# Score products of a cross-attention on eight 32x64 tiles of TensorE instead of four 32x128 tiles

**Trace summary.** How to read it: one execution, slowest core, us unless ns; L and a number is a source line. 1 busy time by engine, 2 the same in 40 slices (tenths; PEclk the granted TensorE clock), 3 DMA queues, 4 the chain that set the end, 5 groups by cost and what they waited for, 6 DMA issues and landing times.

```text
span 1513.6 us, 20497 instructions
## 1 busy us (share of the span) xinstructions
PE 1510.0 (100%) x7798; PEld 1208.7 (80%) x7798; DVE 837.7 (55%) x1318; ACT 735.6 (49%) x1077; POOL 114.9 (8%) x119
## 2 busy tenths in 40 slices
PE   9999999999999999999999999999999999999999
PEld 6787887878878787887878878787887878878888
DVE  6754836457464564745548464574745648364432
ACT  5753635446363453635536354453634536354442
POOL 1001010010100101010010100101001010100000
DMA  9962322233213222223223312323123223222200
GB/s 372 366 228 70 92 78 60 76 83 96 78 42 103 71 82 78 69 87 73 76 76 93 88 42 76 92 87 78 56 89 83 76 69 91 79 59 69 53 17 15
DMA packets 133745, 138.84 MB, mean 92 GB/s; under 512 B 74322, under 2 KB 105434, under 8 KB 130906
## 3 DMA queue, kind: packets, MB, share of 16 engines
q1 hardware_dynamic: 133722, 138.53, 30.9%
HBM read 78.70 MB, written 48.25 MB: 84 GB/s over the span
## 4 chain that ended last, share of the span: by engine, by line
PE 100%; DVE 0%; issue 0%; DVEq 0%
PE ffn_banks L527 85%; PE att_banks L721 4%; PE att_banks L665 4%; PE att_banks L682 2%; PE att_banks L711 2%; PE ffn_banks L765 1%; PE ffn_banks L755 1%; PE ffn_banks L611 1%; PE ffn_banks L747 0%; PE att_banks L696 0%; PE att_banks L653 0%; PE ffn_banks L553 0%; PE att_banks L553 0%; PE att_banks L639 0%; DVE xln L920 0%; PE att_banks L647 0%
## 5 line engine op out<-in xcount | busy, mean ns | idle before, releaser
L527 PE MATMUL ffn_banks<-b_hi,h_sb 128*128 128x512 f32 x1024 | 403.0, 394 | 0.0
L527 PE MATMUL ffn_banks<-b_lo,h_sb 128*128 128x512 f32 x1024 | 398.7, 389 | 0.0
L527 PE MATMUL ffn_banks<-a_hi,h_sb 128*128 128x512 f32 x1024 | 398.3, 389 | 0.0
L527 PE MATMUL ffn_banks<-a_lo,h_sb 128*128 128x512 f32 x1024 | 398.3, 389 | 0.0
L838 ACT ACTIVATE a_f<-ffn_banks,vec 128x512 f32<-128x512 f32 x128 | 88.3, 690 | 367.2 <-PE ffn_banks L527 367.2
L981 DVE TENSOR_TENSOR a_lo<-a_f,a_hi 128x512 fp32r<-128x512 f32 x128 | 103.9, 812 | 276.1 <-ACT a_hi L839 276.1
L527 PEld LDWEIGHTS ffn_banks<-b_hi,h_sb 128*128 128x128 f32 x1024 | 192.2, 188 | 45.6 <-issue 6.2
L527 PEld LDWEIGHTS ffn_banks<-a_lo,h_sb 128*128 128x128 f32 x1024 | 192.2, 188 | 39.9
L527 PEld LDWEIGHTS ffn_banks<-a_hi,h_sb 128*128 128x128 f32 x1024 | 192.2, 188 | 39.9
L527 PEld LDWEIGHTS ffn_banks<-b_lo,h_sb 128*128 128x128 f32 x1024 | 192.3, 188 | 39.4
L527 PE MATMUL ffn_banks<-ln_hi,w_sb 128*128 128x512 f32 x512 | 203.4, 397 | 0.0
(11 more groups left out here) (118 smaller groups left out, 1540.2 us busy)
## 6 DMA issues: line engine op xcount, KB each, us to landing
blocks_dram<-blocks SPq DMA_DIRECT2D x30, 512.0 KB, 3.1
attn_t<-blocks_dram SPq DMA_DIRECT2D x60, 256.0 KB
h_bits<-in_h SPq DMA_DIRECT2D x8, 1024.0 KB, 20.8
h_sb<-h_bits SPq DMA_DIRECT2D x8, 1024.0 KB, 10.8
x_in<-in_x SPq DMA_DIRECT2D x15, 512.0 KB, 3.6
ln_t<-in_x_t SPq DMA_DIRECT2D x15, 512.0 KB, 4.4
row_blocks_dram<-row_blocks SPq DMA_DIRECT2D x15, 512.0 KB, 4.1
row_blocks<-row_blocks_dram SPq DMA_DIRECT2D x60, 128.0 KB, 3.1
```

The lines of the kernel that those rows point to most:

```text
L527: mm = nc.tensor.matmul(psum, left, right, start=(k == 0 and part == 0), stop=(k == rows - 1 and part == 1))
```

**Old kernel.**

| | value |
|---|---|
| median time | 1515.7 us |
| the profiled execution | 1515.38 us, span 1513.6 us |
| granted TensorE clock | 1.0 |
| PE (TensorE products) busy | 1510.0 us, 100% of the span, 7798 records |
| PEld (weight loads) busy | 1208.7 us, 80%, 7798 records |
| DVE (VectorE) busy | 837.7 us, 55% |
| ACT (ScalarE) busy | 735.6 us, 49% |

**Task.**

```python
def _L0_xattn_ref(x, y, Wq, bq, Wk, bk, Wv, bv, Wo, bo):
    q = _heads(x @ Wq.T + bq)            # 32 x 8 heads x 256 x 32
    k = _heads(y @ Wk.T + bk)            # 32 x 8 heads x 77 x 32
    v = _heads(y @ Wv.T + bv)
    logits = jnp.einsum('bhqd,bhkd->bhqk', q, k) * scale
    logits = logits + causal
    attn = jax.nn.softmax(logits, axis=-1)
    ctx = jnp.einsum('bhqk,bhkd->bhqd', attn, v)
    ctx = ctx.transpose(0, 2, 1, 3).reshape(x.shape[0], Tq, D)
    return ctx @ Wo.T + bo

x = x + _L0_xattn_ref(_layernorm(x, axis=-1), ctx_1024, ...)
# h = silu(x w1) * (x w2); h = gelu(h h1); h = gelu(h h2); out = h w3, weights ternary, 1024 wide
x = x + _L0_ffn_ref(_layernorm(x, axis=-1), ...)
```

**Patch.** Each score product of 128 query tokens becomes two products of 64 query tokens. They write partitions 0 to 63 and 64 to 127 of the same bank, so each uses 32 rows and 64 columns of the array. The loop over the column halves stands outside that over the four heads. Nothing else is changed.

```diff
@@ -48,6 +48,7 @@
 CHUNK = 2048
+SCORE_COLS = 64
@@ -674,13 +675,14 @@
                         for half in range(2):
-                            tokens = slice((2 * n + half) * P, (2 * n + half + 1) * P)
                             for g in range(HG):
                                 at = half * G2 + g * TK
-                                for h in range(4):
-                                    rows = slice(HD * h, HD * (h + 1))
-                                    mm = nc.tensor.matmul(ab[:, h, at:at + TK], q_t[rows, g, tokens],
-                                                          k_t[rows, g, n * TK:(n + 1) * TK], start=True, stop=True)
+                                for c in range(0, P, SCORE_COLS):
+                                    tokens = slice((2 * n + half) * P + c, (2 * n + half) * P + c + SCORE_COLS)
+                                    for h in range(4):
+                                        rows = slice(HD * h, HD * (h + 1))
+                                        mm = nc.tensor.matmul(ab[c:c + SCORE_COLS, h, at:at + TK], q_t[rows, g, tokens],
+                                                              k_t[rows, g, n * TK:(n + 1) * TK], start=True, stop=True)
                         mm.then_inc(s_ready, 1)
```

**Forecast.** TensorE, busy for the whole span, was taken to bound the kernel. Faster rounds, less some loss from twice the instructions, were to take 0.3 us off each of 32 score steps, 10 us in all: 1506 us, range 1501 to 1536.

**Outcome.** The kernel needs nearly the same time, 0.14% less.

The kernel after takes 1513.61 us against 1515.74 us (20 runs each), a ratio of 0.9986 with a 95% interval of 0.998 to 0.9992. That is 2.1 us less, where 10 us less was forecast. The granted clock is 1.0 in both.

What follows compares the result with a forecast made beforehand.

Steps and rivals of the forecast that it cites:

- The sign: Whole kernel: forecast faster, 1506 us; chances 0.48 faster by over 0.2%, 0.14 within 0.2%, 0.38 slower by over 0.2%.
- Whatever a score step gains, the kernel gains: Score steps on TensorE, feed-forward products directly before and behind: their saved time passes fully to the kernel, 10 us.
- The mechanism in the array: Score products: loading 128 query columns, about 103 ns, limits a round, not streaming 77 columns, 66 ns; halved load about 51 ns.
- All eight tiles side by side: Score step: if all tiles overlap, a round takes 66 ns plus some 10 ns, eight rounds about 0.6 us, not 0.98 us.
- Loss from twice the instructions: Score step with 64 records, not 32: some loss allowed for, leaving 0.3 us a step off.
- The feared floor: Score records: each load and product might have its own floor of 28 ns, so 64 take about 1.75 us.
- The slower case: Score steps: at 28 ns a record, 0.7 us a step more, kernel near 1538 us; slower by over 0.2%, chance 0.38.

**Why the prediction missed: right about the load and the tiles, a smaller saving, and a hidden deadline.**

The prediction was 1506 us, 10 us faster, from 0.3 us off each of 32 score steps; the range was 1501 to 1536 us. The kernel takes 1513.6 us, 2.1 us faster. The sign and the range held, the size failed. Two steps of the prediction failed, and they cost about the same: the score steps gained 5.7 us and not 9.6 us (3.9 us), and 3.8 us of their gain went into a new wait.

**"Whatever a score step gains, the kernel gains": failed, by VectorE's deadline.** The main cause why 5.7 us of gain show as 2.1 us is a wait that didn't exist before, 3.8 us in all. In 14 of the 15 passes of the main loop GpSimd adds 1024 elements per partition for 2.4 us, started by a transfer that the scores don't influence. VectorE's subtraction a_lo, with both operands in SBUF, starts while this addition runs and doesn't finish before it: it takes 1.77 us instead of 0.68 us in the pass looked at. Behind it stands the read of a PSUM bank that TensorE overwrites next. Before the change that read ended 0.30 us ahead of the product that needed it. TensorE now comes about 0.4 us sooner, measured from the first of the pass's two score steps, and waits: that product starts 0.17 us late, and the one behind it another 0.10 us, 0.27 us a pass. With GpSimd's addition cut to 8 elements the changed kernel takes 1509.6 us, 4.0 us less, all products at their usual distance; with the same cut the kernel before takes 1515.8 us, no change. The 6.0 us from 1515.6 to 1509.6 us are thus what the new score steps bring when nothing else waits. The size of the wait follows TensorE's lead, with the addition left as it is: with score steps 0.08 us shorter still (38 key columns in place of 77) the 14 stretches of products behind the second score step are 5.6 us longer than before the change and not 3.8 us, and in two runs with longer steps (each product issued twice, or a pause put in) they are not longer at all. The Trainium skill, "SBUF — State Buffer", section "SBUF: two separate sides", says that a VectorE operation with two SBUF inputs and a GpSimd operation that reads SBUF share one pair of ports by an exclusive lock, held for the whole instruction; the trace agrees, with an end of a_lo 0.55 us behind GpSimd's end in both kernels, and 0.68 us without the long addition.

**The mechanism in the array: right.** The prediction said that the old step was limited by loading the 128 query columns, about 103 ns for each round of four records. With the streamed key columns halved, the old step kept rounds of 112 ns and went from 1.06 to 1.03 us only; with the same halved key columns, rounds on 64 query columns took 59 ns. (The 123 ns that the prediction read for a round was too much: the first round takes 171 ns, the others 112 ns.) The Trainium skill, "TensorE: Matmul & The Clock Gate", section "LDWEIGHTS (loading the stationary operand)", gives columns / 1.2 ns; by that page an estimate for 128 columns is 107 ns, and the measured 112 ns are near it.

**All eight tiles side by side: right, for half of the step.** The forecast round of eight records was 66 ns of streaming plus some 10 ns. Behind a first round of 118 ns, the rounds of the first 32 records take 66 to 70 ns, and these records start within 0.30 us in all.

**Loss from twice the instructions: mis-sized.** The forecast took 0.3 us off a step, which leaves about 0.07 us for this loss; 0.18 us off were measured (1.061 to 0.883 us). Behind the 33rd record of every step comes a break of 0.06 us, and then the mean pace is 11.7 ns a record instead of 8.4 ns; the second 32 records need 0.41 us instead of 0.30 us. Had the quick rounds gone on to the end, the step would take about 0.72 us (an estimate: starts over 0.320 + 3 x 0.066 + 0.047 us, and 0.153 us to the next product), so the slow half costs about 0.16 us a step, over 5 us in the kernel. Another order of the products left the break where it was and the step at 0.88 us. Halving the streams left the break behind the 33rd record and the pace behind it at 10.6 ns a record. Twice the products kept one break and 11.4 ns a record behind it (1.60 us a step, 1533.0 us). And with two other products as a pause between the halves, the second half ran as quickly as the first. So the slow pace belongs to a long row of short records, and not to their content or order and only for a small part to their streamed columns. A stock of ready instructions that runs out is a reading that fits all four; the traces don't show that stock itself, and the pause rests the array as well as it fills the stock. A stock that is refilled steadily at this pace would be used up at an earlier record when the quick rounds are quicker; yet the break stays behind the 33rd record when they take 0.27 us in place of 0.32 us. How the stock is filled, and so the cause of the slow pace, stays open. The Trainium skill, "TensorE: Matmul & The Clock Gate", section "The mechanism", speaks of a 64-deep reorder window for TensorE; a break behind 33 records, each a load and a product, agrees with such a depth without proving it.

**The feared floor: absent.** The slower case put each load and product at 28 ns. Records start 7 ns apart within a round, on the old tiles as well; 28 ns was a mean that held the waits between the rounds. The worst mean pace seen is 11.7 ns. (The sum for this case compared 1.75 us from the first start to the last with the whole step of 1.06 us; against the 0.86 us between the same starts it would have been 0.9 us a step more.)

**The account.** 5.7 us from the steps, 0.6 us from the short stretch of products between the two score steps of a tile (the traces show no reason for it), minus 3.8 us of waits, is 2.5 us. In the two profiled executions the first score step began at 20.3 us before and at 20.7 us after the change, so that the gain of the first two steps only made up for the later beginning: the third score step starts at 63.49 us before and at 63.51 us after. This beginning lies between 20.2 and 21.1 us in the nine profiled executions of this case, whatever was changed. That takes off the last 0.4 us, and 2.1 us are left, as the medians have it; the two profiled spans differ by 1.9 us.

**What to carry to other kernels.**

When TensorE is busy all the time, ask not only what a shorter step saves but how much slack the next bank to be overwritten has: here 0.30 us of slack against 0.4 us of lead a pass, and 0.27 us of it became a wait. Look at the other engines for an operation much longer than its like (1.36 us beside 0.68 us on one line) before the change, since it shows a hold-up that costs nothing yet. And when a tile shape doubles the count of very short records, judge the pace of a long row of them separately from that of the first thirty.

**What the runs showed of the hardware that was not expected.**

- Eight 32x64 tiles run side by side: eight float32 records with 77 columns each start within 47 ns, and behind the first round (118 ns) rounds follow each other at 66 to 70 ns, against 112 ns for four records on 32x128 tiles, where the load of the columns is the limit.
- Behind the 33rd record in a row of such short products the mean pace is 11.7 ns a record in place of 8.4 ns, at the same place in all 32 steps and in both orders tried; after a pause of two 128-column products, the quick pace is back.
- A VectorE subtraction with two SBUF operands that starts while GpSimd adds two SBUF tensors ends 0.55 us after GpSimd does, in each of the 14 passes before and after, and takes 1.77 us against 0.68 us undisturbed in the pass looked at; the operation before it, which takes one of its operands from PSUM, started in the same GpSimd addition and kept its 0.75 us.
